# Last stage of an eight-core kernel: another order of sums and projection on TensorE, and of reciprocals and square on ScalarE

### What does this kernel compute?

```python
x_fwd = wkv_scan(real_w, u, k, v)
x_bwd = jnp.flip(wkv_scan(real_w, u, jnp.flip(k, 1), jnp.flip(v, 1)), 1)
x_bi = 0.5 * (x_fwd + x_bwd)
h = jax.nn.sigmoid(r) * x_bi
mu = jnp.mean(h, axis=-1, keepdims=True)
var = jnp.var(h, axis=-1, keepdims=True)
h = (h - mu) * jax.lax.rsqrt(var + LN_EPS) * ln_g + ln_b
out = jnp.einsum('btc,dc->btd', h, Wo)
# then x = x + out
```

### What was edited?

In TensorE's loop the sums of a pair are issued ahead of the projection of the pair one lower. In ScalarE's loop the square of the mean moves from the head of the body to a place behind the scaling of the next chunk and the reciprocals of this one.

```diff
@@ TensorE
             for n in range(NCH + 4):
+                if pairs(n, 2):
+                    sums_of((n - 2) // 2)
                 if pairs(n, 4):
                     project((n - 4) // 2)
-                if pairs(n, 2):
-                    sums_of((n - 2) // 2)
                 if pairs(n, 3):
                     subtract_mean((n - 3) // 2)
@@ ScalarE
             for n in range(NCH + 4):
-                if pairs(n, 3):
-                    square_mean((n - 3) // 2)
                 if has(n + 1):
                     scale_chunk(n + 1)
                 if has(n):
                     invert(n)
                 if pairs(n, 3):
+                    square_mean((n - 3) // 2)
                     inverse_deviation((n - 3) // 2)
                 if pairs(n, 2):
                     squares((n - 2) // 2)
```

### What does the profiler show before the change?

One profiled execution on the slowest core, in us unless ns is written; L12 is line 12 of the kernel. 1 busy time (PEld: TensorE's weight loads), 2 busy tenths in 40 slices (PEclk: granted clock), 3 DMA queues, 4 the chain that ended last, 5 costly groups with the idle time before them and its releaser, 6 DMA issues. The chain is left out here.

```text
span 1908.3 us, 24672 instructions; the slowest of 8 cores (1890.8 to 1908.3 us)
## 1 busy us (share of the span) xinstructions
PE 1414.7 (74%) x9196; PEld 1000.8 (52%) x9196; DVE 1459.1 (76%) x1584; ACT 851.9 (45%) x1845; POOL 410.0 (21%) x306
## 2 busy tenths in 40 slices
PE   0799999999489999987656768784766566227666
PEld 0455567777489999987533442221655444113322
DVE  5888945654399898895899945667777999687882
ACT  1588845444166646551554520000333566555552
POOL 1466711211000000000233300000533554400000
PEclk9999979999799999998678888886888787568888
DMA  9566625555678777784899959995323332343332
GB/s 288 179 209 207 207 89 188 176 184 176 187 204 229 191 196 214 196 218 131 203 266 261 255 141 274 297 300 154 125 70 123 127 135 99 138 150 138 129 114 66
DMA packets 254096, 345.09 MB, mean 181 GB/s; under 512 B 16788, under 2 KB 181849, under 8 KB 253845
## 3 DMA queue, kind: packets, MB, share of 16 engines
q1 hardware_dynamic: 153465, 245.38, 43.3%
q10 hardware_dynamic: 88320, 55.59, 10.1%
q0 software_dynamic: 12192, 42.54, 8.0%
HBM read 216.96 MB, written 126.49 MB: 180 GB/s over the span
## 5 line engine op out<-in xcount | busy, mean ns | idle before, releaser
L731 PE MATMUL dw_p<-dw_it,dw_tt 128*128 128x128 f32 x2688 | 313.4, 281 | 43.4 <-DVE dw_tt L630 24.4
L731 PEld LDWEIGHTS dw_p<-dw_it,dw_tt 128*128 128x128 f32 x2688 | 311.7, 197 | 45.6 <-issue 25.2
L232 POOL TENSOR_TENSOR np_xs<-np_xt,np_xs 128x1024 fp32r<-128x1024 f32 x64 | 167.1, 2615 | 283.4 <-ACT np_xs L354 173.9
L630 DVE TENSOR_TENSOR dw_tt<-dw_mask,dw_tw 128x6192 f32<-128x6192 f32 x28 | 184.7, 6601 | 22.0 <-DMA dw_tw<-in_turned_w 17.7
L1013 PE MATMUL bc_p<-bc_z,bc_wc 128*32 128x256 f32 x2304 | 139.3, 406 | 58.2 <-DVE bc_z L1072 49.6
L845 DVE SCALAR_TENSOR_TENSOR dw_vo<-dw_vi,dw_wv,dw_vo 128x1024 f32<-128x1024 f32 x128 | 163.2, 1282 | 3.2
L1072 DVE STREAM_TRANSPOSE bc_z<-bc_xp 128x1536 f32<-128x1536 f32 x56 | 157.6, 2917 | 7.6 <-DMA bc_xp<-d 7.6
L1208 PE MATMUL ap_p<-ap_vt,ap_pw 96*96 96x512 f32 x256 | 136.0, 693 | 32.4 <-DMA ap_xt<-in_x 32.4
L913 POOL DMA_DIRECT2D bc_xp<-d x80 | 43.5, 551 | 531.4 <-POOLq L51 403.7
L1013 PEld LDWEIGHTS bc_p<-bc_z,bc_wc 128*32 128x32 f32 x2304 | 79.8, 117 | 117.8 <-DVE bc_z L1072 52.5
L405 DVE BATCH_NORM_STATS2 np_bn<-np_xt 128x6 f32<-128x512 f32 x192 | 120.0, 679 | 27.2 <-DMA np_xt<-in_x_tiles 26.3
(11 more groups left out here) (402 smaller groups left out, 3240.5 us busy)
## 6 DMA issues: line engine op xcount, KB each, us to landing
np_xt<-in_x_tiles SPq DMA_DIRECT2D x64, 768.0 KB, 6.2
u<-np_ut SPq DMA_DIRECT2D x32, 1024.0 KB, 4.6
d<-dw_ot ACTq DMA_DIRECT2D x28, 1024.0 KB, 9.3
dw_it<-u SPq DMA_DIRECT2D x54, 512.0 KB, 7.0
bc_xp<-d SPq DMA_DIRECT2D x100, 144.0 KB, 6.2
bc_xp<-d POOLq DMA_DIRECT2D x48, 288.0 KB, 6.6
t<-bc_xt ACTq DMA_DIRECT2D x16, 768.0 KB, 6.9
ap_vt<-d SPq DMA_DIRECT2D x16, 768.0 KB, 20.0
```

The source lines that it names most:

```text
L232: nc.gpsimd.tensor_tensor(xs[:, n % NS, 1, 0:3:2, :], tile_of(n)[:, 0:3:2, :], plain(xs[:, n % NS, 0, 0:3:2, :]), ALU.subtract).then_inc(l ...
L630: nc.vector.tensor_tensor(tt[:, n % NT, :, :].rearrange("p m (y i) -> p m y i", i=3), mask[:, :].rearrange("p (a y i) -> p a y i", a=1, i= ...
L731: last = mm(po[k % NBANK][:, c * W:(c + 1) * W], tt[:, n % NT, 3 * at + dx, 0:H], it[:, n % 2, at, dx:dx + W], start=dx == 0, stop=dx == 2 ...
```

### How long did it take before?

| | |
|---|---|
| time, median of 3 runs | 1910.29 us (1906.8 to 1975.59) |
| profiled execution: its own time | 1909.98 us |
| profiled execution: span of the slowest core (core 3) | 1908.3 us |
| spans of the 8 cores | 1890.8 to 1908.3 us |
| TensorE busy | 1414.7 us (74%) |
| VectorE busy | 1459.1 us (76%) |
| ScalarE busy | 851.9 us (45%) |
| GpSimd busy | 410.0 us (21%) |
| 1750 to 1800 us, of 50 us: TensorE, VectorE, ScalarE busy | 32.28, 41.22, 27.50 us |

### What happened to the run time?

Change in run time: +1.4%.

The changed kernel takes 1937.4 us in the median of 7 runs (before, on the same chips, 1910.35 us in 8); the ratio is 1.0141 with a 95% interval of 1.0126 to 1.0156. The profiled execution took 1934.96 us, and its slowest core is again core 3 with a span of 1933.2 us.

The account below looks back on a forecast made before the run. The prediction bounded the last stage by VectorE's residual waiting for the projection behind both sums: five rounds +22 us, last two +6, pair 0 about 1 back, +27 in all, giving 1937 us, range 1927 to 1947.

Parts of the forecast that it names:

- The round from one normalising multiply to the next: Last stage, one pair of chunks: gated values, both sums, projection, residual, quotient, next multiply; 30.3 us against some 26 before.
- the first sums: TensorE's first sums of a pair, now ahead of the projection: 6.2 us with slow start, against 3.45 before.
- the loss at TensorE's start: TensorE starts slowly after its idle time and loses 2 to 3.3 us.
- Five such rounds: Five rounds of the last stage at 30.3 us, against some 26 before, cost 22 us.
- The slow start: TensorE's loss after idle time, 2 to 3.3 us, would be paid by the sums; the projection then takes 6.0 us.
- The last two rounds, without a scan: Multiply waits for mean subtraction and inverse deviation behind the projection: about 26 us each against 23, 6 us together.
- Pair 0: First of the last stage's eight pairs of chunks: gets about 1 us back from the reciprocals.
- the sum: Change in the last stage's time over its rounds: +27 us, all on the path that ends the kernel.
- VectorE's wait at the quotient: VectorE waits 3.37 us for ScalarE's square, ahead of the reciprocals; ScalarE's new order removes that wait.
- The case for no slowdown: TensorE loses nothing at its start, sums and projection running on end: round 27.5 us, kernel ends near 1917 us.

### Why was the prediction right?

The forecast was 1937 us, and 1937.4 was measured, against 1910.35 for the kernel before. The main cause is the one it named: with both sums in front, TensorE delivers the projection of a pair only after the next pair has been gated and summed, and VectorE, which takes its work in a fixed order, stands 8.6 to 9.1 us at seven of the eight residuals and 14.8 at the other, waiting for it. In the last stage that wait rises from 13.9 to 76.2 us in total. With VectorE's residual of the first six pairs moved one step later, and TensorE's and ScalarE's order left as changed, the time fell to 1915.4 us, a ratio to the kernel before of 1.0025 (1.0002 to 1.0049).

Point by point:

- The round from one normalising multiply to the next was put at 30.3 us, through both sums and the projection to the residual, and took 30.7 by that path. The term that was mis-sized is the first sums, put at 6.2 us and measured at 6.64: the loss at TensorE's start was taken as 2.8 us, and was 3.2. Five such rounds cost 23.5 us (153.4 against 129.9) and not 22.
- The slow start was to move from the projection to the sums. It did: the projection fell from 7.9 to 6.0 us and the first sums rose from 3.45 to 6.64. Its cause, which the forecast left at "idle time", is the granted clock: 0.50 (1.2 GHz) at the start of the sums, after 12.9 us of idle TensorE, and 1.00 (2.4 GHz) by the second sums. With extra matmuls in the idle time it was 1.00 at once and the first sums took 3.70 us. The Trainium skill ("TensorE: Matmul & The Clock Gate", What's actually happening) says that "the default state is throttled, and activity releases the throttle"; on that, the trace agrees, with 0.50 behind the 12.9 us of idle time and 1.00 by the second sums.
- The last two rounds, without a scan, were put at 26 us each against 23. They took 26.7 and 25.3, against 22.8 and 23.3: 5.9 us more together, where 6 were forecast. There it is inverse deviation behind the projection that releases the multiply.
- Pair 0 got back 1.3 us where about 1 was forecast. What was not in the sum is some 0.9 us at the very end: the last projection took 8.87 us and not 7.92.
- That the time was met to 0.4 us is partly luck. From its first gating to its end the last stage grew by 29.0 us on core 3, and by 28.1 on the mean of the eight cores, where the sum has 27. The time of the slowest core also depends on when that core begins the stage, which differed by 4.2 us on core 3 between the two profiled executions, and the five runs of the changed kernel that enter the ratio took 1934.3 to 1938.2 us, 1935.6 in their median.
- One step gave ScalarE's new order (the square of the mean behind the reciprocals) a credit that it does not earn here. The forecast said that this order removes VectorE's wait at the quotient. In the changed kernel that wait would have gone without it: with TensorE's order alone the quotient waited 3.0 us in all from 1690 us on (20.3 and 6.4 in the kernel before), and the kernel took 1939.0 and 1940.4 us, the same as the whole change within 3 us. VectorE comes to the quotient late, from the residual, and finds the reciprocals ready in either order. The sum was not hurt, since it took the round's path by way of the residual.
- ScalarE's new order on its own is worth much more: with it alone the ratio to the kernel before was 0.9876 (0.9777 to 0.9975, from three runs), and the seven rounds of the last stage took 159.0 us instead of 176.0. With TensorE's order alone they took 204.3. The change as made thus joins a half that gains 17 us to one that costs 28, and the second hides the first.
- The case for no slowdown, that TensorE loses nothing at its start, was put at a round of 27.5 us and an end near 1917. With extra matmuls in TensorE's idle time the round was 27.8 us on core 3 where it was granted 1.00, and the kernel took 1925.4, a ratio of 1.0065 (1.0042 to 1.0088). Of the 8 us above the estimate, about 4 are, on core 3, rounds in which the slow start came back: two of five took 29.5 us. The order thus costs time without the slow start too, and the slow start made it dearer; how much the order alone costs is known only from the rounds of 27.8 us, which are still longer than the 26.0 us of a mean round before.

### What carries over to other kernels?

When two pieces of work swap places on one engine, ask for each what it waits for and who waits for it in the same round: the sums needed a value made later than the projection's input, and the projection had a reader that stood early in another engine's fixed order. Follow one whole round with the new order and put the loss at the start behind idle time on whichever piece now comes first. Judge the parts of a change apart: here one half alone was faster than the kernel before, and a trace of the whole shows almost nothing of it, because the other half's wait covers the one that it removes.

### What did the runs show of the hardware?

Filling TensorE's idle time did not give the full clock on every core. In the profiled execution of the kernel with extra matmuls, six cores were granted 0.97 to 0.99 on average between 1720 and 1870 us, but core 0 only 0.82 and core 1 only 0.84. Core 0 then took 4.4 us for the first sums, 4.2 for the second and 7.35 for the projection, 16.0 us together, about as long as the 16.1 us of the changed kernel with its slow start (6.64, 3.43 and 6.02): on that core the extra work gained nothing. This is one execution, and no run here shows whether the extra work lowered the clock of these two cores: in another execution of the same kernel, of 1920.55 us, the mean clock of the whole run was 0.879 to 0.885 on all eight cores, against 0.865 and 0.869 on cores 0 and 1 in this one. And on core 3, 2.6 us of idle TensorE were followed by sums at full speed in four rounds and by a granted clock of 0.50 (1831.0 to 1834.0 us) in one.
